# Scaling the queries by their norms on GpSimd before the scores, with other Pool work moved around it

### What is the reference?

```python
qkv = shift_token(x) @ wqkv                  # 8 heads of 64
q, k, v = jnp.split(qkv, 3, axis=-1)
q = l2norm(q) * qs                           # t / clip(norm(t), 1e-12)
k = l2norm(k) * ksc
q, k = rotary_xpos(q, k)                     # q*cos*scale + rotate_half(q)*sin*scale
sim = jnp.einsum('bhwid,bhwjd->bhwij', bq * 8, bk)   # windows of 64, own and previous
sim = jnp.where(mask, -jnp.finfo(sim.dtype).max, sim)
o = jnp.einsum('bhwij,bhwjd->bhwid', softmax(sim), bv)
x = x + o @ wo                               # then the gated MLP with its residual
```

### Which lines change?

Pool now clips the inverse norm of each query and multiplies the 512 query elements of the tile by it, inside the projection loop (`normalise_q`), two tiles behind. `maximum` scales by a constant and qinv is gone. `front` no longer waits for `times_sin`; it and `times_sin` wait for the normalised queries instead. The first two `front` calls of a layer move to the end of the projection loop, `times_sin` of tile 0 moves by one tile. In layer 1, three of the four chunks of table scaling move from the projection loop into the attention loop on Pool. The mask's fill value is -3.0e38, the clearing of old keys is dropped, and the exponential table of ScalarE is loaded ahead of the first key and query copies.

```diff
@@ -420,11 +418,18 @@
+                def normalise_q(t):
+                    T = TILES * l + t
+                    pool.wait_ge(s_nr, (TILES + 1) * l + min(t + 3, TILES + 1))
+                    q = qk_all[:, t, 0:HEADS, :]
+                    row = rn[:, t + 2, 0, :]
+                    g.tensor_scalar(row, row, 1.0 / NORM_MIN, None, ALU.min).then_inc(s_qc, 1)
+                    pool.wait_ge(s_qc, T + 1)
+                    g.tensor_tensor(q, q, row[:, :, None].to_broadcast([P, HEADS, DH]), ALU.mult).then_inc(s_qn, 1)
+
                 def front(t, T, u):
                     pool.wait_ge(s_scaled, 3 * (TILES // CHUNK * l + t // CHUNK + 1))
-                    if t >= 2:
-                        pool.wait_ge(s_ts, 2 * T + 1)
-                    pool.wait_ge(s_qs, T + 1)
+                    pool.wait_ge(s_qn, T + 1)
                     pool.wait_ge(s_ks, T + 1)
                     after(pool, s_tt, 2 * (T - 1))
                     g.tensor_tensor(tc[u].rearrange("p (s h) d -> p s h d", s=2), qk_all[:, t].rearrange("p (s h) d -> p s h d", s=2),
@@ -435,14 +440,17 @@
                 for t in range(TILES):
                     if t + 2 < TILES:
                         stage(t + 2, t % 2)
-                    if l and t == 1:
-                        pool.wait_ge(s_s, 2 * TILES * l)
-                        g.memset(kring[:, :, 3, :], 0.0).then_inc(s_kz, 1)
+                    if l and t == TILES - 5:
                         pool.wait_ge(s_tab, 64 * (l + 1))
-                    if l and 2 <= t < 10:
-                        (scale_sin if t % 2 else scale_cos)(l, t // 2 - 1)
-                    if t in (11, 13):
-                        front((t - 11) // 2, TILES * l + (t - 11) // 2, (t - 11) // 2)
+                        scale_cos(l, 0)
+                    if l and t == TILES - 4:
+                        scale_sin(l, 0)
+                    if t >= 2:
+                        normalise_q(t - 2)
+                    if t >= TILES - 2:
+                        front(t - (TILES - 2), TILES * l + t - (TILES - 2), t % 2)
+                normalise_q(TILES - 2)
+                normalise_q(TILES - 1)
                 def step(t, u):
                     T = TILES * l + t
@@ -452,6 +460,12 @@
                     after(pool, s_pt, 2 * T)
                     g.tensor_tensor(pr.rearrange("p (b k) -> p b k", b=8), sc[u].rearrange("p (b k) -> p b k", b=8),
                                     sinv[:, :, None].to_broadcast([P, 8, P]), ALU.mult).then_inc(s_pn, 1)
+                    c = t // CHUNK + 1
+                    if l and c < TILES // CHUNK:
+                        if t % CHUNK == 0:
+                            scale_cos(l, c)
+                        if t % CHUNK == 1:
+                            scale_sin(l, c)
                 each_tile(0, TILES, step)
                 if l + 1 < DEPTH:
@@ -672,7 +686,6 @@
                     if t == 0:
                         pe.wait_ge(s_vsv, TILES * (l + 1))
                         pe.wait_ge(s_ks, TILES * (l + 1))
-                        after(pe, s_kz, l)
                     after(pe, s_mx, 8 * (T - 1))
                     pe.wait_ge(s_kev, T + 1)
                     pe.wait_ge(s_qev, T + 1)
@@ -883,6 +896,7 @@
                 each_tile(0, TILES, project)
                 act.wait_ge(s_ss, TILES * (l + 1))
                 root(rn[:, TILES:TILES + 2, 0], ss[:, TILES:TILES + 2, 0])
+                nc.scalar.preload_act_table(ACT.Exp)
                 def save_keys(t, T, u):
                     act.wait_ge(s_tt, 2 * T + 1)
@@ -927,8 +941,6 @@
                     if t + 1 < TILES:
                         save_keys(t + 1, T + 1, 1 - u)
                         save_queries(t + 1, T + 1, 1 - u)
-                    if t == -1:
-                        nc.scalar.preload_act_table(ACT.Exp)
                     if t == TILES:
                         save_centred(0)
                     if t >= 1:
@@ -1166,7 +1178,7 @@
                 def times_sin(t, T, u, h):
                     dve.wait_ge(s_scaled, 3 * (TILES // CHUNK * l + t // CHUNK + 1))
-                    dve.wait_ge(s_qs, T + 1)
+                    dve.wait_ge(s_qn, T + 1)
                     dve.wait_ge(s_ks, T + 1)
                     after(dve, s_tt, 2 * (T - 1))
                     qh, th = (z.rearrange("p (s h) d -> p s h d", s=2) for z in (qk_all[:, t], ts[u]))
@@ -1175,18 +1187,14 @@
                                     scaled[:, 1, :, t:t + 1, o].to_broadcast([P, 2, HEADS, 32]),
                                     ALU.mult).then_inc(s_ts, 1)
-                each_tile(0, TILES - 2, project)
+                each_tile(0, TILES - 1, project)
                 times_sin(0, TILES * l, 0, 0)
-                project(TILES - 2, 0)
                 times_sin(0, TILES * l, 0, 1)
                 project(TILES - 1, 1)
                 sum_q(TILES - 1, 1)
                 times_sin(1, TILES * l + 1, 1, 0)
                 invert(rn[:, TILES:TILES + 2, 0], TILES + 1)
                 times_sin(1, TILES * l + 1, 1, 1)
-                dve.wait_ge(s_nr, (TILES + 1) * (l + 1))
-                v.tensor_scalar(qinv[:], rn[:, 2:TILES + 2, 0, :], 1.0 / NORM_MIN, -1.0, ALU.min, ALU.mult).then_inc(s_qi, 1)
-                dve.wait_ge(s_qi, l + 1)
                 def maximum(t, T, u):
                     after(dve, s_pn, T - 1)
@@ -1194,7 +1202,7 @@
                         dve.wait_ge(s_s, 2 * T + b + 1)
                         for g in range(PAIRS):
                             c, s = PAIRS * b + g, ps[:, score_bank(u, b), P * g:P * (g + 1)]
-                            v.tensor_tensor_reduce(sc[u][:, P * c:P * (c + 1)], s, (mask2_first if t == 0 else mask2)[:].rearrange("p a k -> p (a k)"), scale=qinv[:, t, 2 * g + b:2 * g + b + 1],
+                            v.tensor_tensor_reduce(sc[u][:, P * c:P * (c + 1)], s, (mask2_first if t == 0 else mask2)[:].rearrange("p a k -> p (a k)"), scale=-1.0,
                                                    scalar=-NEG, op0=ALU.add, op1=ALU.min, accum_out=smax[:, u, c:c + 1]).then_inc(s_mx, 1)
                 def invert_sums(t, T, u):
```

More of the change, by code:

```diff
@@ L30 @@
 NEG = -3.0e38
-NEG_LOCAL = -1.0e30
 NORM_MIN = 1.0e-12
@@ L99, in build @@
         v_dram = nc.dram_tensor("v_dram", (TILES, P, INNER), F, kind="Internal").ap()
-        qinv = sb("qinv", [P, TILES, HEADS])
         ss, rn = (sb(n, [P, TILES + 2, 2, HEADS]) for n in ("ss", "rn"))
@@ L154, in build @@
             "hs_high_staged", "hs_low_staged", "qkv_in_psum", "squared", "q_saved", "v_saved", "k_saved", "sumsq_made")]
-        s_nq, s_nr, s_qi, s_kz = sem("norm_rooted"), sem("norm_inverted"), sem("q_scale_made"), sem("old_keys_cleared")
+        s_nq, s_nr, s_qc, s_qn = sem("norm_rooted"), sem("norm_inverted"), sem("q_norm_clipped"), sem("q_normed")
         s_sqk, s_ssk = sem("k_squared"), sem("k_sumsq_made")
@@ L339, in _ @@
                         v = m[a:b, half, :]
-                        chain(g.affine_select(out=v, in_=v, compare_op=ALU.is_ge, fill=NEG_LOCAL, base=0,
+                        chain(g.affine_select(out=v, in_=v, compare_op=ALU.is_ge, fill=NEG, base=0,
                                               pattern=[[-1 if own else 1, WINDOW]],
                                               channel_multiplier=1 if own else -1))
-            chain(g.memset(mask2_first[0:64, 1, :], NEG_LOCAL))
+            chain(g.memset(mask2_first[0:64, 1, :], NEG))
             chain(g.memset(ss[:], 1.0))
```

### What does the profiler show before the change?

One profiled execution on the slowest core, in us unless ns is written; L12 is line 12 of the kernel. 1 busy time (PEld: TensorE's weight loads), 2 busy tenths in 40 slices (PEclk: granted clock), 3 DMA queues, 4 the chain that ended last, 5 costly groups with the idle time before them and its releaser, 6 DMA issues.

```text
span 526.9 us, 12230 instructions
## 1 busy us (share of the span) xinstructions
PE 453.6 (86%) x4284; PEld 365.1 (69%) x4284; DVE 348.3 (66%) x1105; ACT 356.0 (68%) x1007; POOL 267.3 (51%) x249
## 2 busy tenths in 40 slices
PE   6687889988997699999984998996899999994973
PEld 3456778886776588888863776775688888863752
DVE  2666445548899777777643555998677777635474
ACT  2334434342996888878878475996888788877664
POOL 6652430001343666666651565980866666542791
PEclk9989999997998999999998798997999999997996
DMA  8442400000232322223382000333122222210002
GB/s 256 138 99 43 82 1 0 1 2 0 109 130 86 128 82 83 82 83 89 87 184 46 0 1 33 128 120 111 42 83 81 83 81 83 83 41 0 0 2 80
DMA packets 42185, 37.71 MB, mean 72 GB/s; under 512 B 21986, under 2 KB 28428, under 8 KB 42124
## 3 DMA queue, kind: packets, MB, share of 16 engines
q1 hardware_dynamic: 42124, 36.92, 23.8%
HBM read 27.47 MB, written 9.44 MB: 70 GB/s over the span
## 4 chain that ended last, share of the span: by engine, by line
PE 40%; DVE 31%; ACT 9%; issue 5%; POOL 5%; DVEq 0%; POOLq 0%; ACTq 0%
DVE big L1197 8%; PE ps L682 6%; PE ps L714 6%; PE ps L552 4%; DVE ss L1152 3%; DVE qk_all L1140 3%; DVE ss L1146 3%; PE ps L693 3%; PE ps L770 3%; PE ps L772 3%; PE ps L771 3%; DVE nmax L1037 3%; DVE ot L1209 3%; PE ps L572 2%; ACT big L903 2%
## 5 line engine op out<-in xcount | busy, mean ns | idle before, releaser
L903 ACT ACTIVATE big<-big,smax 128x128 f32<-128x128 f32 x256 | 99.3, 391 | 21.0 <-DVE smax L1197 21.0
L430 POOL TENSOR_TENSOR big<-qk_all,scaled 128x1024 f32<-128x1024 f32 x32 | 77.0, 2406 | 53.9 <-DVE big L1174 23.6
L453 POOL TENSOR_TENSOR big<-big,sinv 128x1024 f32<-128x1024 f32 x32 | 60.7, 1897 | 38.0 <-DVE sinv L1203 38.0
L659 PE MATMUL ps<-ident,big 128*128 128x128 f32 x256 | 64.9, 293 | 8.2 <-DVE big L1174 2.5
L1197 DVE CUSTOM_DVE_ANT_0 big<-ps,mask,qinv 128x128 f32<-128x128 f32 x240 | 67.7, 347 | 4.2 <-PE ps L682 1.1
L659 PEld LDWEIGHTS ps<-ident,big 128*128 128x128 f32 x256 | 37.2, 145 | 16.8 <-issue 10.5
L903 ACT ACTIVATION_READ_ACCUMULATOR big<-big,smax 128x1 f32 x256 | 48.3, 189 | 0.0
L417 POOL CAST hs_hi<-x 128x128 fp32r<-128x128 f32 x16 | 4.6, 290 | 75.2 <-DVE x L1080 54.9
L572 PE MATMUL ps<-qk_all,big 128*128 128x128 f32 x272 | 37.6, 283 | 5.2 <-DVE big L231 2.7
L693 PE MATMUL ps<-ident,big 128*128 128x128 f32 x256 | 38.9, 274 | 3.5 <-POOL big L453 1.8
L845 ACT ACTIVATE big<-ps,bias 128x129 f32<-128x129 f32 (+15 forms) x16 | 18.7, 1168 | 34.4 <-DVE bias L1040 34.4
(11 more groups left out here) (162 smaller groups left out, 1251.1 us busy)
## 6 DMA issues: line engine op xcount, KB each, us to landing
v_dram<-v_tmp SPq DMA_DIRECT2D x32, 256.0 KB, 2.0
vs<-v_dram SPq DMA_DIRECT2D x32, 256.0 KB, 2.8
vm<-v_dram SPq DMA_DIRECT2D x62, 128.0 KB, 3.1
scaled<-in_xpos SPq DMA_DIRECT2D x8, 512.0 KB, 6.5
qk_all<-in_rope SPq DMA_DIRECT2D x4, 512.0 KB, 8.9
wqkv<-in_w_qkv SPq DMA_DIRECT2D x2, 768.0 KB, 4.2
big<-in_x SPq DMA_DIRECT2D x4, 256.0 KB, 8.2
out<-qk_all SPq DMA_DIRECT2D x4, 256.0 KB, 2.3
```

What stands on the lines that cost most here:

```text
L430: g.tensor_tensor(tc[u].rearrange("p (s h) d -> p s h d", s=2), qk_all[:, t].rearrange("p (s h) d -> p s h d", s=2), scaled[:, 0, :, t:t + ...
L453: g.tensor_tensor(pr.rearrange("p (b k) -> p b k", b=8), sc[u].rearrange("p (b k) -> p b k", b=8), sinv[:, :, None].to_broadcast([P, 8, P] ...
L659: mm(ps[:, bank, P * g:P * (g + 1)], cos[:, c:c + P], ident[:], is_transpose=True, start=True, stop=False)
L903: act_fn(sc[u][:, P * c:P * (c + 1)], sc[u][:, P * c:P * (c + 1)], ACT.Exp, scale=-1.0, bias=smax[:, u, c:c + 1], accum_out=ssum[:, c:c + ...
```

### What were the times without the change?

| | |
|---|---|
| measured | 529.49 us (528.71 to 531.23) |
| profiled execution | 528.71 us, its span 526.9 us |
| busy share of the span | PE 86%, ScalarE 68%, VectorE 66%, Pool 51% |
| chain that ended last | PE 40%, VectorE 31%, ScalarE 9%, issue 5%, Pool 5% |
| the maxima, L1197 (VectorE) | 8% of that chain, its largest entry |
| cosine product, L430 (Pool) | 32 times, 2406 ns each |
| product with the inverse sums, L453 (Pool) | 32 times, 1897 ns each |
| one projected tile on the chain, near 158 us | 0.69 (L1140) + 0.60 (L1146) + 0.60 (L1152) + 0.17 (L1158) us, next tile's L1140 2.15 us later |
| one attention tile on the chain, near 221 us | first maxima at 221.14, next tile's at 227.50 |

### What did the forecast say?

The prediction took the attention loop to be bound by a ring through VectorE, then TensorE's output projection and next scores. Sum: 529.5 + 52 - 10 + 6 = 577.5 us; predicted 578 us, range 540 to 600.

### What happened to the run time?

Change in run time: +1.6%.

The changed kernel takes 538.44 us (535.39 to 540.34, 4 runs) beside 529.16 us for the kernel before: 1.0156 times as long, with a 95% interval of 1.0114 to 1.0199.

A forecast was written before the change was run, and what follows sets the result against it.

The forecast's parts named there:

- The forecast mechanism: Attention loop: without the wait Pool's cosine product starts first and holds VectorE's sine half, 2.0 us a tile on the ring.
- 52 us in all: Attention loops: 2.0 us of holding a tile for some 13 tiles in each of two layers, 26 x 2.0.
- the old pace of the maxima: Attention tile, order of starts: cosine product starts near 223.1 without the wait, sine half is ready at 223.3.
- the strongest case against itself: Attention loop: if a constant scale shortens each maximum, the sine half goes first and nothing blocks; chance of faster 0.10.
- its margin of 0.3 us: Attention tile: Pool's product with the inverse sums ends at 222.99, the sine half starts at 223.31.
- the 524 us that it set there: Whole kernel: end time near 524 us if the sine half goes first and nothing blocks.
- 10 us of relief: Layer 1 attention loop: table scaling between Pool products of some tiles may let the sine half in earlier, 10 us off.
- 3 us a layer: Projection: Pool's added work roughly fills the tile's 2.15 us and the first cosine products come later, 3 us a layer.
- 1 us at most of gain: Table load, clearing and the qinv product: together they give back 1 us at most.

### Why the direction was right and the size wrong

**Main cause of the outcome.** The kernel became 9 us slower because the change gives 7.5 us in the two attention loops and loses about 16 in four places. What it gives: a constant in place of a per-row scale operand. Put alone into the kernel before (which then leaves out the norms of the queries), it shortened each maximum from 347 to 287 ns, a tile from 6.36 to 6.07 us and the kernel by 1.6% (522.05 us; ratio 0.9841, 0.9807 to 0.9875). What it loses, from the traces of the kernels: 3.2 us in the projection and handover of layer 0, 3.4 in those of layer 1, 3.9 in the loop of layer 0, and 5.9 in the loop of layer 1 (96.0 against 90.1 us with the constant alone). Sum: -7.5 + 3.2 + 3.4 + 3.9 + 5.9 = +8.9; the other stages make it -0.2, and the spans differ by 8.7. The largest item is Pool's late scaling of the layer 1 tables: with the wait of `front` back the changed kernel took 533.82 us, and with this scaling cut to one column as well 529.17 us, level with the kernel before; the loop of layer 1 fell from 96.0 to 90.8 us.

**The forecast mechanism is real.** It said that without the wait Pool's cosine product starts ahead of VectorE's sine half and holds it for some 2 us a tile, 52 us in all. With that wait alone dropped from the kernel before, it took 581.13 us, 51 us more. That the two sums agree is in part luck: the sine halves were held for 38.6 us in all, and the rest came with a lower granted clock in the loops (0.92 instead of 1.00 and 0.99), which the forecast had no term for. The Trainium skill, "SBUF — State Buffer", section "SBUF: two separate sides", says that a VectorE instruction with two SBUF inputs and a GpSimd instruction that reads SBUF exclude one another, and that whichever starts first keeps the ports for its whole length. The trace agrees in both orders: the sine half took 2.79 us behind a product that started 0.11 us earlier, and the product took 2.86 instead of 2.36 us when the sine half started 0.05 us earlier. The Trainium skill, "SBUF — State Buffer", section "Who interferes with whom", says that a VectorE instruction with at most one SBUF input does not contend with GpSimd, as long as it is outside the 2-port performance modes. The trace agrees: the maxima, which read PSUM and a mask, kept their 0.21 us under a Pool product.

**The step that failed.** The forecast let the old pace of the maxima, 0.27 us, decide who starts first, for every tile of both layers, and put the constant scale at nothing in its sum. In the changed kernel the maxima are 0.21 us apart: the sine half starts 1.81 us after the start of Pool's product with the inverse sums instead of 2.22, and it is ahead of the cosine product by 0.05 us. So of the 52 us forecast there remained 3.9, and the shorter maxima gave 7.5 us back. With the wait put back the tile of 9.56 us was gone and the loop of layer 0 3.9 us shorter, while the loop of layer 1 stayed the same. The 3.9 us are that tile and its neighbour of 6.92, where one gap between two maxima was 0.17 us wider and let Pool be first. The forecast had named this branch as the strongest case against itself, with its margin of 0.3 us, and did not follow it; and the 524 us that it set there left out the other losses. That the kernel became slower at all, as forecast, is luck: the cause it was forecast for made up 3.9 us, less than the constant gave back.

**A term with the wrong sign.** The scaling moved into layer 1's loop was taken as 10 us of relief, since it might let sine halves in. It cost 5.2 us: with it cut to one column the loop took 90.8 instead of 96.0 us. A sine half is the first user of each newly scaled table, and one waited 2.54 us for it (5.7 us in all); three others, of 0.7 us each without the scaling, took 1.75, 1.39 and 1.39 us beside Pool's scaling of the cosine table or the product behind it.

**A term of the right size, by another way.** The forecast gave projection and handover 3 us a layer, since Pool's new work would fill the projection tile; they cost 3.2 and 3.4. In layer 0 the projection itself kept its pace (35.3 and 35.2 us between its first and its last high-part matmul). The loss came behind it: the first transpose came 1.3 us later, behind a pair of sine halves of 4.03 us that were held by Pool's products; the scores another 1.15 us later; and they took 1.98 us instead of 1.10 at the lower clock. With the first cosine products made to wait for the sine halves the pair took 1.89 us and the stage 1.8 us less, of which, by my estimate from the transposes, 1.1 us is the clock's and 0.7 the order's. In layer 1 the projection did grow, from 33.8 to 35.7 us, with TensorE waiting 1.2 us for Pool's split of the input; then it waited 3.5 us for the first cosine product, where before it waited 2.45 us for VectorE.

**Small ones.** Table load, clearing and the product for qinv were given 1 us at most of gain, which the forecast then left out of its sum; moving the table load back made no difference (537.94 us). The masks' fill value and the dropped clearing of old keys were not tried by themselves.

**Open.** Where the gap of 0.17 us between two maxima comes from isn't known. It stands in the same tile of layer 0 in every kernel, the kernel before too, and the changed kernel with the table load moved back also had a long tile (9.33 us) there. Dropped wait and constant scale were not put together into the kernel before; that the shorter maxima took the loss of 51 us away is read from the two timelines. Why the granted clock fell in one handover and not in another isn't shown.

### What carries over to other kernels?

Where two engines exclude one another on a resource, ask which starts first and by how much, and recompute that margin with every duration that the change touches: without the wait the loss was 51 us with maxima 0.27 us apart, and 4 us in the kernel where they were 0.21 us apart. A wait that only fixes an order can be worth keeping: with it back the changed kernel went from 1.0156 to 1.0073 times the kernel before. Work moved into a loop with idle time still has a first reader, and the wait of that reader is its price.

### What did the runs show that was not expected?

- A scale operand read per row instead of a constant costs 60 ns in this masked maximum (347 against 287 ns for 128x128), and the instructions start 0.27 instead of 0.21 us apart.
- A held instruction can cost more than its hold: the sine half lost 2.1 us, but the tile 3.5. TensorE waited 1.98 us, its granted clock fell after that, and the next scores took 1.98 us instead of 1.10.
- The same handover in layer 1, with the same VectorE times and the same 4.4 us until the first transpose, took 8.3 us at a granted clock of 1.00 and 10.9 at 0.64.
